# State-space stage: the end of one batch and the start of the next in one block of work

**Profile.** One profiled execution on the slowest core, in us unless ns is written; L12 is line 12 of the kernel. 1 busy time (PEld: TensorE's weight loads), 2 busy tenths in 40 slices (PEclk: granted clock), 3 DMA queues, 4 the chain that ended last, 5 costly groups with the idle time before them and its releaser, 6 DMA issues. The chain is left out here.

```text
span 6564.3 us, 143540 instructions
## 1 busy us (share of the span) xinstructions
PE 5071.2 (77%) x47932; PEld 3285.6 (50%) x47932; DVE 4391.2 (67%) x8853; ACT 2737.8 (42%) x4047; POOL 1138.7 (17%) x2975
## 2 busy tenths in 40 slices
PE   3886588668857878976995897699589766876799
PEld 2554355445535554544663564466456434544455
DVE  3886588568847883547775875787487555665455
ACT  2453355245524541213662464266246444543421
POOL 2110001010001100010440243044124312211100
PEclk8887788777877888987997998899799878988899
DMA  2442244134414432001101010110101021121300
GB/s 58 98 95 62 78 96 96 51 89 96 98 42 99 96 82 54 13 26 41 28 23 49 19 26 25 39 28 25 49 16 28 26 72 55 37 65 57 100 7 20
DMA packets 212268, 355.03 MB, mean 54 GB/s; under 512 B 59428, under 2 KB 124980, under 8 KB 210500
## 3 DMA queue, kind: packets, MB, share of 16 engines
q1 hardware_dynamic: 211780, 348.39, 20.1%
HBM read 127.64 MB, written 66.65 MB: 30 GB/s over the span
## 5 line engine op out<-in xcount | busy, mean ns | idle before, releaser
L963 ACT ACTIVATE n_PT<-n_PS 128x1024 f32<-128x1024 f32 (+1 forms) x768 | 777.3, 1016 | 316.8 <-PE n_PS L865 146.1
L1021 DVE TENSOR_REDUCE n_mp<-n_PS 128x1 f32<-128x512 f32 (+3 forms) x1536 | 738.7, 550 | 109.0 <-PE n_PS L817 72.9
L728 POOL TENSOR_SCALAR_AFFINE_SELECT n_PT<-n_PT 128x256 f32<-128x256 f32 (+2 forms) x2048 | 656.0, 348 | 848.7 <-ACT n_PT L963 806.0
L1470 PE MATMUL s_PS<-s_RX,s_RB 64*128 64x192 f32 x4096 | 556.4, 428 | 176.5 <-DVE s_E L1769 80.7
L1470 PEld LDWEIGHTS s_PS<-s_RX,s_RB 64*128 64x128 f32 x4096 | 455.2, 247 | 301.7 <-issue 193.5
L1021 DVE TENSOR_REDUCE a_mp<-a_PS 128x1 f32<-128x512 f32 (+3 forms) x768 | 381.1, 551 | 188.8 <-PE a_PS L817 169.3
L252 PE MATMUL m_ps<-m_xT,m_W 128*128 128x512 f32 x1024 | 464.6, 597 | 2.5 <-DVE m_Wd L431 2.5
L1769 DVE TENSOR_TENSOR s_E<-s_E,s_PS 128x512 f32<-128x512 f32 x512 | 333.6, 681 | 192.7 <-ACT s_Btok L1645 192.7
L817 PE MATMUL n_PS<-n_KT,n_QT 112*128 112x512 bf16 (+3 forms) x1536 | 425.1, 340 | 47.1 <-DVE n_mp L1021 17.4
L1634 ACT ACTIVATE s_E<-s_PS 128x512 f32<-128x512 f32 x512 | 278.0, 594 | 406.0 <-PE s_PS L1459 405.5
L883 PE MATMUL n_PS<-n_PT,n_Vst 128*9 128x128 f32 x12288 | 416.8, 276 | 37.3 <-POOL n_PT L728 25.2
(11 more groups left out here) (478 smaller groups left out, 10325.4 us busy)
## 6 DMA issues: line engine op xcount, KB each, us to landing
s_CS<-s_kk SPq DMA_DIRECT2D x512, 128.0 KB, 2.3
s_CS<-s_ang SPq DMA_DIRECT2D x512, 128.0 KB, 2.4
s_tauB<-s_tau_rows SPq DMA_DIRECT2D x272, 128.0 KB, 2.5
n_QT<-n_mst SPq DMA_DIRECT2D x128, 128.0 KB
n_q_parts<-n_QpT SPq DMA_DIRECT2D x48, 256.0 KB
n_QT<-n_q_parts SPq DMA_DIRECT2D x128, 96.0 KB
s_DR<-s_decays SPq DMA_DIRECT2D x512, 3.0 KB
s_DW<-s_decays SPq DMA_DIRECT2D x512, 3.0 KB
```

The costliest lines, as they stand in the source:

```text
L728: return self.pool.affine_select(out=x, in_=x, compare_op=ALU.is_ge, fill=0.0, base=base, pattern=[[0, n] for n in shape[:-1]] + [[sign, s ...
L963: act.activation(self.PT[g % 2][:, u, 0:n], self.ubuf(at)[:, 0:n], ACT.Exp).then_inc(self.s["P_taken"], 1)
L1021: ins = dve.tensor_reduce(self.mp[:, k0 // 4, 0, i:i + 1], bank[:, col:col + kn * P], AX, ALU.max)
L1470: mm = pe.matmul(GB[1 - k % 2][:, hh, c, :], RB[q][r, t:t + P], RX[q][r, 2 * k + c, :], start=True, stop=True)
```

**Old kernel.**

| what | us |
|---|---|
| time, median of 3 (lowest, highest) | 6541.26 (6539.9, 6553.72) |
| the profiled execution: its time, its span | 6566.19, 6564.3 |
| last work of the first batch's pairs on VectorE (L1790) | 598.16 |
| load of the second batch's rows issued, its first transpose | 661.60, 667.04 |
| first product of the second batch's first pair (L1470) | 771.36 |
| PE busy, VectorE busy, ScalarE busy, over the whole span | 5071.2, 4391.2, 2737.8 |

**Task.**

```python
zxbcdt = x @ W_in                        # z 512, xs 512, B 64, C 64, dt 64 columns
dt = softplus(dt_raw + dt_bias)          # (T, 64), one step size for each head
a = exp(-exp(A_log) * dt)
Bh, Ch = rms(Braw) + B_bias, rms(Craw) + C_bias          # for each head
phi = cumsum(dt, axis=1)[..., None] * rope_freqs
Bh, Ch = rope(Bh, phi), rope(Ch, phi)
u = xh * dt[..., None]
h = a_t * h + u_t * b_t;  y = h . c_t    # the scan over tokens
y = SSD_SCALE * y + D_param * xh
g = y * silu(z)
g = g * rsqrt(mean(g * g) + EPS) * norm_w
x = layernorm(x + g @ W_out)
```

**Patch.** The body of the batch loop is split. A function "between" now holds, on every engine, the output part of batch b and the input part of batch b+1 in one list, chunk by chunk: turn the gated rows of a chunk, multiply the next batch's chunk with the z and xs columns of W_in, then the chunk's product with W_out. It runs once without an output part ahead of the loop, and once without an input part behind it. The next batch's rows are loaded into a second place (xnext, the tiles ang and kk) during the last pairs; xin is loaded again later for the residual sum. The columns for the step sizes come first, B and C in all chunks second, z and xs last. The gated product goes to U instead of Y, the factor D of half the chunks and the last two layer-norm products move to GpSimd, and the output products of two chunks share one PSUM bank, taken by VectorE after each second chunk. The store of a batch and its wait stand on the queue of SyncE behind the input part's DMAs of the next batch.

```diff
-        ang = sb("ang", [P, T])
-        kk = sb("kk", [P, T])
+        AK = sb("AK", [P, 2, T])
+        ang, kk = AK[:, 0, :], AK[:, 1, :]
+        xnext = AK[:, :, :].rearrange("p n t -> p (n t)").rearrange("p (c d) -> p c d", d=D)
...
+
+        def batches(eng, body, *cursors):
+
+            with loop(eng, BATCH - 1, *cursors) as b:
+                body(b, True)
+            body(BATCH - 1, False)
...
+                def begin():
+                    sp.wait_ge(s["tau_ready"], tar.next())
+                    sp.sem_inc(s["apart"], 1)
+                    sp.dma_start(TD[0:H, :], tau[:, :]).then_inc(s["tau_stored"], 16)
+                    sp.dma_start(TD[H:H + 4, :], tau[0:4, :]).then_inc(s["tau_stored"], 16)
+                    sp.wait_ge(s["tau_stored"], tst.next(32))
+                    sp.sem_inc(s["apart"], 1)
+                    tau_rows(0)
                     sp.wait_ge(s["L_split"], lsp.next())
+                    sp.sem_inc(s["apart"], 1)
                     for part, src in enumerate((LTb12[0:H, :], LTb12[H:, :], LTb3)):
...
+                def end(b):
                     sp.wait_ge(s["res"], res.next())
                     sp.sem_inc(s["apart"], 1)
                     sp.dma_start(o_v[b], xin[:, :, :]).then_inc(s["stored"], 16)
                     sp.wait_ge(s["stored"], stored.next(16))
                     sp.sem_inc(s["apart"], 1)
+
+                def body(b, more):
+                    with loop(sp, GROUPS - 1, (trg, 1), (rx, 2), (lr, 8), (agr, 1)) as m:
+                        pairs(m, False)
+                    sp.wait_ge(s["angle_ready"], agr.next())
+                    sp.sem_inc(s["apart"], 1)
+                    if more:
+                        sp.dma_start(xnext, x_v[b + 1]).then_inc(s["x_loaded"], 16)
+                    sp.wait_ge(s["U_staged"], us.next(PAIRS))
+                    sp.sem_inc(s["apart"], 1)
+                    sp.dma_start(U[:, :, :], XD).then_inc(s["XS_loaded"], 16)
+                    pairs(GROUPS - 1, True)
+                    rx.n += 2
+                    if more:
+                        begin()
+                    end(b)
+                    if more:
+                        sp.dma_start(xin[:, :, :], x_v[b + 1]).then_inc(s["x_again"], 16)
+
+                begin()
+                sp.dma_start(xin[:, :, :], x_v[0]).then_inc(s["x_again"], 16)
+                batches(sp, body, (res, 1), (stored, 16), (lsp, 1), (lst, 48), (trg, GROUPS), (rx, PAIRS),
...
+                def end():
+
+                    pool.wait_ge(s["LN_ready"], lnr.next())
+                    pool.sem_inc(apart, 1)
+                    pool.tensor_tensor(xin[:, :, :], xin[:, :, :], mv[:, :, 0:1].broadcast_to([P, NT, D]), ALU.subtract)\
+                        .then_inc(s["own_pool"], 1)
+                    pool.wait_ge(s["own_pool"], own.next())
+                    pool.sem_inc(apart, 1)
+                    pool.tensor_tensor(xin[:, :, :], xin[:, :, :], rl[:, :, :].broadcast_to([P, NT, D]), ALU.mult)\
+                        .then_inc(s["res"], 1)
+
+                def body(b, more):
                     with loop(pool, GROUPS - 1, (Yr, 2)) as m:
                         pairs(m, False)
+                    pool.wait_ge(s["XS_loaded"], xsb.next(16))
+                    pool.sem_inc(apart, 1)
+                    pool.tensor_tensor(U[:, 0:4, :].rearrange("p c (h d) -> p c h d", d=HD),
+                                       U[:, 0:4, :].rearrange("p c (h d) -> p c h d", d=HD),
+                                       Dbc[:, :].rearrange("p (o h q) -> p o h q", o=1, q=1)
+                                       .broadcast_to([P, 4, H, HD]), ALU.mult).then_inc(s["d_half"], 1)
                     pairs(GROUPS - 1, True)
+                    if more:
+                        begin()
+                    end()
+
+                begin()
+                batches(pool, body, (norm, 1), (Ud, 1), (wer, 1), (Yr, PAIRS), (xsb, 16), (lnr, 1), (own, 1))
...
+                def inputs_zx(c):
+                    o = 4 * (c % 2)
+                    if c >= 2:
+                        pe.wait_ge(s["z_taken"], zt.next())
+                        pe.wait_ge(s["xs_taken"], xst.next())
+                        pe.sem_inc(apart, 1)
+                    for bank in range(2):
+                        for k in range(KD):
+                            mm = pe.matmul(ps[o + bank], xT[k][:, c * P:(c + 1) * P], Win[:, k, bank * DI:(bank + 1) * DI],
+                                           start=(k == 0), stop=(k == KD - 1))
+                    mm.then_inc(s["z_ready"], 1)
+
+                def turn_g(c):
+                    if c:
+                        pe.wait_ge(s["gT_copied"], gTc.next())
+                        pe.sem_inc(apart, 1)
+                    for k in range(4):
+                        mm = pe.transpose(XB[:, k * P:(k + 1) * P], U[:, c, k * P:(k + 1) * P], ident[:, :])
+                    mm.then_inc(s["gT_ready"], 1)
+
+                def result(c):
+                    pe.wait_ge(s["gT_copied"], gTc.base + gTc.n + 1)
+                    pe.sem_inc(apart, 1)
+                    if c % 2 == 0 and c:
+                        pe.wait_ge(s["out_taken"], outt.next())
+                        pe.sem_inc(apart, 1)
+                    for k in range(4):
+                        mm = pe.matmul(YB[:, (c % 2) * D:(c % 2 + 1) * D], gT[c % 2][:, k, :], Wout[:, k, :],
+                                       start=(k == 0), stop=(k == 3))
+                    if c % 2:
+                        mm.then_inc(s["out_ready"], 1)
+
...
+                def between(done, more):
+                    if more:
+                        pe.wait_ge(s["x_loaded"], xl.next(16))
+                        pe.sem_inc(apart, 1)
+                    if done:
+                        across(1)
+                    if more:
+                        turn_x(0)
+                        turn_x(1)
+                    if done:
+                        turned()
+                    if more:
+                        turn_x(2)
+                        turn_x(3)
+                        steps()
+                        inputs_bc()
+                    if done:
+                        pe.wait_ge(s["g_ready"], gr.next())
+                        pe.sem_inc(apart, 1)
+                    for c in range(NT):
+                        if done:
+                            turn_g(c)
+                        if more:
+                            inputs_zx(c)
+                        if done:
+                            result(c)
+                        if more and c == 1:
+                            turn_steps()
+                        if more and c == 2:
+                            ends()
+                        if more and 3 <= c < 7:
+                            turn_v(2 * c - 6)
+                            turn_v(2 * c - 5)
+                    if done:
+                        gTc.next()
+                        pe.wait_ge(s["out_taken"], outt.next())
+                        pe.sem_inc(apart, 1)
+                    if more:
+                        pe.wait_ge(s["z_taken"], zt.next(2))
+                        pe.wait_ge(s["xs_taken"], xst.next(2))
+                        pe.wait_ge(s["Dm_ready"], Dmr.next())
+                        pe.sem_inc(apart, 1)
+                        pe.matmul(ps[0][:, 0:PAIRS * NT], par[:, :, :], Dm[:, :, :], start=True, stop=True)\
+                          .then_inc(s["Dc_ready"], 1)
+                        pe.matmul(ub[:, :, 0], ident[:, :], zero[:, :], start=True, stop=True)
+                        for half in range(2):
+                            decays(0, half)
+                        pe.wait_ge(s["vT_copied"], vtc.next())
+                        pe.wait_ge(s["U_done"], udn.next())
+                        pe.wait_ge(s["Dc_taken"], Dct.next())
+                        pe.sem_inc(apart, 1)
+
...
+                def between(done, more):
+                    if more:
+                        copy_x(0, 2)
+                    if done:
+                        stage()
+                    if more:
+                        copy_x(2, 4)
+                        act.wait_ge(s["dt_raw"], absr.next())
+                        act.activation(absd, dtr, ACT.Abs).then_inc(s["own_act"], 1)
+                        act.wait_ge(s["own_act"], own.next())
+                        act.activation(absd, absd, ACT.Exp, scale=-1.0).then_inc(s["own_act"], 1)
+                        act.wait_ge(s["own_act"], own.next())
+                        act.activation(absd, absd, ACT.Ln, bias=1.0).then_inc(s["log_ready"], 1)
+                    if done:
+                        act.wait_ge(s["g_ready"], gr.next())
+                        for c in range(NT):
+                            ins = act.activation(VT[:, c // 2, c % 2 * DI:(c % 2 + 1) * DI], U[:, c, :], ACT.Square, accum_out=sg2[:, c:c + 1])
+                        ins.then_inc(s["own_act"], 1)
```

(234 more changed lines are left out.)

202 lines of the change are left out of this document (62 added, 140 removed).

**Effect.** Run time went down by 3.4%.

The changed kernel takes 6322.96 us (median of 4, 6316.38 to 6331.47), the kernel before 6546.32 us (median of 4, 6539.9 to 6553.72). The ratio is 0.966, 95% interval 0.9645 to 0.9675: 223 us less. In a second comparison, on one chip, the ratio was 0.9652 (0.9631 to 0.9672), 6321.06 against 6558.44 us.

A forecast was written before the change was run, and what follows sets the result against it. Between batches no engine was taken as the limit: engines take turns and the rest is waiting. Three boundaries, each 73 us shorter (219), and 20 us from the first input part take 6541 to about 6302 us, range 6240 to 6385.

The forecast's parts named there:

- the 173 us between two batches: Kernel before, 598.4 to 771.4 us, three times: no pair of heads runs, engines take turns, TensorE busy 83 us, VectorE about 70.
- The store and load, the input products and the step chain: At each boundary: 11 us of store and load, 33.4 us of input products and the steps, sums and norms leave the path.
- TensorE's 83 us: TensorE's busy time per boundary: stays, or becomes some 73 us if denser work is granted more clock than 0.59 to 0.73.
- a head of 10: Start of each boundary: gate passes of about 10 us that other work does not cover.
- a tail of 19: Behind the last chunk: layer-norm statistics, sines, their copies and the first pair's products stay uncovered, 19 us.
- SyncE's wait for the store: On SyncE, before it sends tables for later pairs: counted as covered, so no time was added.
- The pairs are untouched: Work on the pairs of heads within each batch: no change in time was forecast.
- The first batch's input part: Before the first batch's pairs, about 104 us long: loses some 20 us as steps and sums run beside the input products.

**Why the prediction was right.**

The main cause of the measured outcome: at each of the three places where one batch ends and the next begins, the time from the last scan (VectorE runs one for each pair of heads) to the first one of the next batch went from 189.1, 189.2 and 188.9 us to 115.8, 116.4 and 113.4, together 221.7 us. The first batch's start gave another 23.8 us, and the end of the stage was unchanged. Interleaving the two halves carries 31 of the 73 us at a boundary: with everything else kept and only the halves one after the other, scan to scan was 147 us, and the kernel took 6401.24 us against 6321.06. The other 42 us came, as the traces are read, from the layer norm, the store and the load leaving the way (19.4), and from the step sizes being made beside the input products (20), with a shorter gate.

- *No engine limits the 173 us between two batches; they take turns.* Right. With the same products on TensorE the way from the last pair's work to the first product fell from 172.9 to 90.1 us. The busy times were read too high: in the 172.9 us TensorE has 79.8 us, not 83, and VectorE 65.0, not 70, as 7.3 us of TensorE's in the last stretch, not 4, belong to the first pairs.
- *The store and load, the input products and the step chain leave the path.* Right. In the kernel that finished the output half before it began the input half, the way from the last pair's work to the first turning of the next batch's rows was 46.8 instead of 68.6 us, and from there to the first product 83.9 instead of 104.3. The shares of the single moves within these (rows loaded ahead, GpSimd's share, one output bank) were read from the trace, not run alone.
- *TensorE's 83 us become some 73 through a better clock; with a head of 10 and a tail of 19 that makes about 100, 73 less.* The difference came out (73.3, 72.8, 75.6), but by luck, from other terms. The way had a head of 14.6 us (569.96 to 584.52) for the 10, the chunks 63.3 us (to 647.81) for the 73, and a tail of 12.3 us for the 19. The clock did rise, from 0.69 to 0.88 over the way, and TensorE's busy time fell from 79.8 to 67.7 us. Part of that work (step columns, B and C, 7.5 us) ran under the head, and the sines ran beside the last chunks and not behind them. So it was 90 us and not 100. 9.4 of the 10 us were spent again: 1.5 ahead of the last pair's work and 7.9 in the first pair.
- *SyncE's wait for the store is covered.* This step failed. In batches 2 to 4 the second scan followed the first after 18.7 to 19.4 us instead of 13.0 to 13.2, which gave back 17.7 us. With the tables (the sines and cosines for the next pairs) issued ahead of that wait it was 13.5 to 13.6 and the kernel took 6305.81 us against 6321.06.
- *The pairs are untouched.* Not the first one. From its first product to its scan it took 20.3 us instead of 12.4. Two products of VectorE took 3.26 and 4.62 us instead of 1.28, since GpSimd ran the layer norm's two passes at that time, and VectorE had waited another 2.3 us for the copy of xs to land. With the two passes on VectorE the products took 1.28 us and the kernel 6305.64 us. In the sum over the four batches (1701.3 us both times) none of this shows: the other pairs took 19.5 us less, which nothing here explains and the prediction did not foresee, so that the sum stayed the same by chance.
- *The first batch's input part loses 20 us.* 23.8 measured.

The forecast was 239 us less; the medians moved by 223, and by 237 in the second comparison, where the kernel before took 6558.44 us.

The two stretched products fit what the Trainium skill says in "SBUF — State Buffer", section "SBUF: two separate sides": VectorE with two SBUF inputs and a GpSimd operation that reads SBUF share one pair of ports, and whichever starts first keeps it for its whole instruction. By that rule the trace agrees. The product of the first pair that began at 666.65 under GpSimd's pass of 665.23 to 668.84 ended at 669.91, 1.1 us behind it; the next ended at 674.46, 1.1 us behind the pass that ended at 673.38. VectorE's product at 665.45, which takes one input from PSUM, ran twice in 1.29 us beside the same pass.

**What to carry to other kernels.**

Where a loop's last part waits in one order of the engines and the next turn's first part in another, both can go into one list on each engine; here that gave 31 us at a boundary. The room for it is read beforehand from the busy times of the two parts: TensorE's 79.8 of 172.9 us left 93, of which all the moves together gained 83 on this way and 73 to 76 from scan to scan. Then look at what stands behind the merged part: a wait for a result that nobody needs soon (here the store on SyncE's queue) belongs behind the transfers that the next pairs do need. The kernel with that order took 15 us less in 6321. Work moved to an idle GpSimd was not free while VectorE read two SBUF operands: it saved VectorE 4.6 us and cost it 5.3.

**What the runs showed of the hardware.**

GpSimd took 3.61 us for the layer norm's subtraction over 128x2048 f32 that took VectorE 2.29 us, and while it ran this and the multiplication two products of VectorE took 5.3 us longer, more than both passes took on VectorE (4.6 us).

The granted clock can repeat with the pairs. The program handles the pairs in twos, and for long stretches the clock repeats every two pairs. Four neighbouring windows of the third batch of the changed kernel, from scan to scan:

```profile
1259.83:1273.41 13.58, 12.96 (x113) 7.95 (x113) 10.94 (x15) 4.50 (x10) 1.74 (x2) 0.75 0.63 141
1273.41:1287.13 13.72, 10.20 (x109) 7.81 (x108) 13.33 (x18) 9.60 (x14) 0.66 (x2) 0.87 0.20 57
1287.13:1300.71 13.58, 12.96 (x113) 7.96 (x113) 10.94 (x15) 4.51 (x10) 1.74 (x2) 0.75 0.63 140
1300.71:1314.43 13.72, 10.19 (x109) 7.81 (x108) 13.33 (x18) 9.60 (x14) 0.67 (x2) 0.87 0.21 57
```

and three pairs of the second batch:

```profile
725.89:740.39 14.50, 10.98 (x94) 9.81 (x98) 13.46 (x19) 7.68 (x11) 1.11 (x2) 0.67 0.14 38
740.39:757.41 17.02, 15.07 (x134) 8.69 (x126) 10.94 (x15) 6.43 (x14) 1.71 (x2) 0.78 0.57 126
757.41:771.13 13.72, 10.12 (x108) 7.61 (x108) 13.33 (x18) 8.94 (x13) 0.67 (x2) 0.88 0.21 55
```

In the third batch the mean clock is 0.75 and 0.87 by turns over nearly the whole batch, each pair 13.6 or 13.7 us long. In the second, pairs of 14.5 and 17.0 us come where it was 0.67 and 0.78, and a few of 13.9 to 15.8 us later on. A batch of the same work took 423.0 us in the one case and 430.3 in the other (416 to 430 over all kernels run), which hides a few us gained or lost in its first pairs. Whether the low clock made those pairs long, and what sets where it falls, was not isolated.
